# Two layers of cross attention and feed-forward on eight cores: the squared relu of layer 0 moves from ACT to DVE, with a new order on all engines

## The chip, the cores and the metric

The kernel runs on the 8 cores of one Trainium2 chip. The work is split by batch: every core computes the same program on its own share of x and of the context, and no core talks to another. The metric is the device time of the slowest core, in microseconds. All instructions of an engine run in the order in which the program lists them; the engines wait for each other by semaphores only.

## The reference, cut to what matters

x and the context are 64 sequences of 64 tokens with 128 features, fp32. Layer norm stands before every block, each block's output is added to x.

```python
x = x + L0_xattn(layernorm(x), ctx)   # 16 heads of 8, softmax over the 64 keys of the sequence
# layer 0's feed-forward, on y = layernorm(x), y_prev = y shifted by one token:
r     = sigmoid((mu_r * y + (1 - mu_r) * y_prev) @ W_r.T)
k     = (mu_k * y + (1 - mu_k) * y_prev) @ W_k.T
k_act = square(relu(k))               # the operation that the change moves
x = x + r * (k_act @ W_v.T)
x = x + L1_xattn(layernorm(x), ctx)   # as layer 0, with biases and an output projection
# layer 1's feed-forward: 8 experts, each token weighs its 2 best by softmax of router logits
w     = top-2 of softmax(y @ router.T + router_bias), zero elsewhere
act_e = (clip(up_e) + 1) * silu-like(min(gate_e, 7)),  gate_e, up_e = y @ gate_up_e + bias
x = x + sum over e of w_e * (act_e @ down_e + down_bias_e)
```

## The kernel before, in words

**Tiles.** A core holds 512 tokens: 4 tiles of 128 (two sequences each). An attention "run" i is one layer and one tile: runs 0 to 3 are layer 0, runs 4 to 7 layer 1. Everything is kept in SBUF after the loads at the start; x is updated in place in `early_sb` (seen as `x_all`).

**One run of attention.** DVE measures mean and variance (`measure_run`, L173, L175), POOL turns them into scale and shift by three small instructions (`attend_factor`, L179 to L184), ACT applies them (`apply_run`, L188). PE transposes (`turn_tokens`, L393), ACT copies (`copy_tokens`, L397), PE projects the queries (`project_queries`, L403), ACT copies them (`copy_queries`, L412, L414), PE forms the scores of all 16 heads in two PSUM banks (`scores`, L443). DVE takes each bank's row maxima (`find_max`, L451) and subtracts them (`shift`, L459); PE transposes each bank's result back (`turn_shifted`, L465); ACT takes the exponential (`exponentiate`, L473); PE multiplies by the values and row-of-ones (`mix_values`, L489); DVE divides (`normalise`, L497, L499). Keys come as block-diagonal copies: DVE and POOL build those of layer 0 (L305, L311, L322), ACT those of layer 1 (`build_second_keys`, L332, eight instructions). ACT also places the values (`place_values`, L355).

**Layer 0's feed-forward ("mix"), tile t.** `add_attention` and `measure_mix` on DVE, `mix_factor` on POOL, `apply_mix` on ACT, `turn_mix` on PE (L554), `copy_mix` on ACT (two copies, here and shifted by a token, L561, L562), `project_mix` on PE (four products, L570 to L573; k comes out transposed, r not). Then `activate_mix` on ACT: relu of k (L577) and tanh of r/2 (L578). Then `square_mix` on ACT (L582), `mix_kv` on PE (L587), and `finish_mix` on DVE (L592, L594), which adds the gated result to x. `measure_run` of run 4 + t reads that x.

**Layer 1's feed-forward.** 16 units: u = 8 g + e is expert e on half g (two tiles). PE's `gate_up_unit` (L744 to L746, six products: weights and tokens are split into a high and a low part; `split_hi` on ACT, L270, `split_lo` on POOL, L274) writes one of two banks. ACT takes silu and the biased up part (`activate_unit`, L757, L758); for units 0 to 3 it only drains the bank (`drain_unit`, L765, L766) and takes silu later, two units at a time (`activate_gates`, L772), as silu needs a table load (`load_silu`, L266) after which no exponential may follow. POOL clips (`clip_unit`, L778), DVE multiplies (`act_unit`, L787), PE multiplies by the down weights (`down_unit`, L803), DVE weighs with the router's weight and adds to x (`gather_unit`, L820, two instructions). The router: `route` on PE (L647), `rank_logits` (L660 to L666), `rank_experts` and `weigh_experts` (L682 to L700) on DVE; the exponential is ACT's for half 0 (`raise_first`, L671) and POOL's power for half 1 (`raise_logits`, L676). `turn_weights`, `copy_weights`, `sum_biases` and `add_biases` bring in the down biases. SP stores a half when its last gather is done (L848).

**What sets the order.** Each engine's list of steps is written out by hand, from L850 on for PE, then ACT, POOL and DVE. `hold_clock` is one small product of zeros on PE. The waits in the steps do not depend on the order; the lists decide alone which step a waiting step holds up behind it.

## Time and profile before

| | us |
|---|---|
| three runs | 78.2, 78.05, 77.94 (median 78.05) |
| the profiled execution's own time | 77.78 |
| span of its slowest core (core 7), first to last instruction | 76.0 |
| spans of the 8 cores | 75.4 to 76.0 |
| busy in the span: PE 67.4, PE's weight loads 52.6, DVE 61.0, ACT 54.0, POOL 41.5 | |

The own time lies 1.8 us above the span. The granted clock was full on this core throughout (2.4 GHz, the upper of TensorE's two levels). Inside the span, the loads fill the first 16 us, attention and layer 0's feed-forward run until about 47 us, the experts from there to 73.8 us, and the last store ends at 76.0 us.

### The profile page before, as it was taken

The numbers are of one execution on the slowest core, as the hardware profiler recorded it, in microseconds if no ns is written. First come the engines' busy times: TensorE is split into PE (matmuls) and PEld (weight loads), VectorE is DVE, ScalarE is ACT, GpSimd is POOL, SyncE is SP. The second block draws the span as 40 slices with busy tenths as digits, with TensorE's granted clock in tenths as the row PEclk, the third lists the DMA queues.
The fourth block names the chain that finished last, engine by engine and source line by source line (L and its number), as shares of the span: only waits on it lengthen the run. The fifth ranks groups of instructions, "written<-read, shape, count | busy, mean of one in ns | idle before, by whom it ended". The sixth has DMA issues, their size and how long they took to land. (4 is left out here: it accounts for less than half of the span.)

```text
span 76.0 us, 2536 instructions; the slowest of 8 cores (75.4 to 76.0 us)
## 1 busy us (share of the span) xinstructions
PE 67.4 (89%) x946; PEld 52.6 (69%) x946; DVE 61.0 (80%) x200; ACT 54.0 (71%) x146; POOL 41.5 (55%) x92
## 2 busy tenths in 40 slices
PE   3996999998996998889998988999998999999930
PEld 3874736856494783574864627987997999999720
DVE  3847979979998829895998899585877996999970
ACT  1603798999999989769585598599997756865300
POOL 7550899902305572967938876033887499742200
PEclk9999999999999999999999999999999999999999
DMA  0997049920000000000000000000000000020002
GB/s 1 196 206 251 23 71 344 347 104 0 9 4 4 0 0 13 0 0 0 9 0 0 9 0 0 0 9 0 0 0 0 13 0 0 0 69 4 0 0 69
DMA packets 1900, 3.33 MB, mean 44 GB/s; under 512 B 472, under 2 KB 1376, under 8 KB 1760
## 3 DMA queue, kind: packets, MB, share of 16 engines
q1 hardware_dynamic: 1600, 2.98, 13.3%
q10 hardware_dynamic: 288, 0.20, 1.1%
q8 instruction: 7, 0.11, 0.6%
q14 instruction: 5, 0.04, 0.2%
HBM read 2.91 MB, written 0.26 MB: 42 GB/s over the span
## 5 line engine op out<-in xcount | busy, mean ns | idle before, releaser
L451 DVE TENSOR_REDUCE neg_max<-score_bank 128x8 f32<-128x512 f32 x16 | 10.7, 684 | 1.9 <-PE score_bank L443 1.8
L778 POOL TENSOR_SCALAR up_one<-up_one 128x256 f32<-128x256 f32 x16 | 6.6, 412 | 9.2 <-ACT up_one L758 4.3
L459 DVE TENSOR_TENSOR shifted<-score_bank,neg_max 128x512 f32<-128x512 f32 x16 | 10.8, 683 | 0.2
L473 ACT ACTIVATE probs_t<-score_bank 128x512 f32<-128x512 f32 x16 | 9.4, 602 | 1.0 <-PE score_bank L465 0.6
L465 PE MATMUL score_bank<-early_sb,shifted 128*128 128x128 f32 x64 | 9.4, 275 | 0.0
L465 PEld LDWEIGHTS score_bank<-early_sb,shifted 128*128 128x128 f32 x64 | 7.3, 141 | 1.7 <-DVE shifted L459 0.8
L787 DVE SCALAR_TENSOR_TENSOR act_e<-silu,up_one 128x256 f32<-128x256 f32 x16 | 7.2, 463 | 1.2 <-ACT silu L772 0.7
L820 DVE SCALAR_TENSOR_TENSOR early_sb<-score_bank,w_tok,early_sb 128x128 f32<-128x128 f32 x22 | 6.7, 344 | 1.0 <-PE score_bank L803 0.6
L803 PE MATMUL score_bank<-w_down,act_e 128*128 128x128 f32 x44 | 6.9, 279 | 0.3 <-DVE act_e L787 0.3
L188 ACT ACTIVATE xn<-early_sb,attend_shift_by,attend_rstd 128x128 f32<-128x128 f32 x8 | 4.0, 498 | 4.1 <-POOL attend_shift_by L184 4.1
L489 PEld LDWEIGHTS o_bank<-v_bd,probs_t 128*32 128x32 f32 x512 | 5.1, 110 | 1.9 <-ACT probs_t L473 1.2
L332 ACT ACTIVATE k_second<-d_bank,masked_bk,keys_sb 128x512 f32<-128x512 f32 x8 | 6.2, 793 | 0.0
L803 PEld LDWEIGHTS score_bank<-w_down,act_e 128*128 128x128 f32 x44 | 5.8, 190 | 0.5 <-DVE act_e L787 0.5
L179 POOL TENSOR_TENSOR attend_var_eps<-attend_moments,eps 128x1 f32<-128x1 f32 x8 | 1.6, 194 | 8.3 <-DVE attend_moments L175 8.3
L489 PE MATMUL o_bank<-v_bd,probs_t 128*32 128x18 f32 x512 | 5.9, 187 | 0.0
L274 POOL TENSOR_TENSOR gu_lo<-w_gate_up,gu_hi 128x256 fp32r<-128x256 f32 x8 | 5.7, 730 | 0.0
L744 PE MATMUL score_bank<-xm_hi,gu_hi 128*128 128x256 f32 x16 | 5.1, 320 | 0.1
L744 PE MATMUL c_bank<-xm_hi,gu_hi 128*128 128x256 f32 x16 | 5.2, 322 | 0.0
L420 PE MATMUL score_bank<-zeros 128*128 128x256 f32 x8 | 3.8, 654 | 1.2 <-DVE zeros L213 1.2
L181 POOL TENSOR_TENSOR attend_rstd<-attend_var_eps,minus_half 128x1 f32<-128x1 f32 x8 | 4.5, 561 | 0.6
L443 PE MATMUL score_bank<-k_second,q_t 64*64 64x512 f32 x32 | 4.4, 614 | 0.2 <-ACT q_t L412 0.2
L745 PE MATMUL score_bank<-xm_lo,gu_hi 128*128 128x256 f32 x16 | 4.5, 282 | 0.0
(174 smaller groups left out, 196.5 us busy)
## 6 DMA issues: line engine op xcount, KB each, us to landing
w_gate_up<-in_gate_up SPq DMA_DIRECT2D x1, 1024.0 KB, 7.5
w_down<-in_down SPq DMA_DIRECT2D x1, 512.0 KB, 6.0
w_sq<-in_squares SPq DMA_DIRECT2D x1, 448.0 KB, 4.3
early_sb<-in_early SPq DMA_DIRECT2D x1, 256.0 KB, 5.5
out<-early_sb SPq DMA_DIRECT2D x2, 128.0 KB, 1.7
keys_sb<-in_keys_in SPq DMA_DIRECT2D x1, 192.0 KB, 5.2
keys_sb<-in_keys_in SPq DMA_DIRECT2D x1, 142.5 KB, 2.9
early_sb<-in_early ACTq DMA_DIRECT2D x1, 128.0 KB, 5.4
```

The costliest lines, as they stand in the source:

```text
L274: pool.tensor_tensor(gu_lo[:, gu_part(c)], gu_flat[:, gu_part(c)], gu_hi[:, gu_part(c)], ALU.subtract).then_inc(gu_lo_ready, 1)
L332: act.activation(k_second[:, :, :, h, :], d_bank[:].rearrange("p (t b k) -> p t b k", b=2, k=SEQ), ACT.Identity, bias=masked_bk[:, h:h + 1 ...
L451: dve.tensor_reduce(neg_max[:, i, s * HALF:(s + 1) * HALF], by_score(score_banks[i % 2][s][:]), AX.X, ALU.max, negate=True).then_inc(max_d ...
L459: dve.tensor_tensor(by_score(shifted[i % 2][:, s]), by_score(score_banks[i % 2][s][:]), neg_max[:, i, s * HALF:(s + 1) * HALF].unsqueeze(2 ...
L465: mm = pe.transpose(score_banks[i % 2][s][:, n * P:(n + 1) * P], shifted[i % 2][:, s, n * P:(n + 1) * P], ident[:])
L473: act.activation(probs_t[i % 2][:, s * PAIRS:(s + 1) * PAIRS, :], score_banks[i % 2][s][:].rearrange("p (n t) -> p n t", t=P), ACT.Exp, sc ...
L489: mm = pe.matmul(o_bank[tokens, 2 * VW * n:2 * VW * (n + 1)], probs_t[i % 2][:, n, tokens], v_bd[l][:, t, tokens.start // SEQ, n, 0:2 * VW ...
L744: pe.matmul(to, gu_hi[:, w_cols], xm_hi[:, tokens], start=True, stop=False)
L778: pool.tensor_scalar(up_one[k][:], up_one[k][:], LIMIT + 1.0, 1.0 - LIMIT, ALU.min, ALU.max).then_inc(clipped, 1)
L787: dve.scalar_tensor_tensor(act_e[k][:], silu[:, k], SILU_LIMIT, up_one[k][:], ALU.min, ALU.mult).then_inc(act_ready, 1)
L803: mm = pe.matmul(bank[:, tokens], act_e[k][:, tokens], w_down[:, e, :], start=True, stop=True)
L820: dve.scalar_tensor_tensor(xs, bank[:, j * P:(j + 1) * P], w_tok[g][:, j, e:e + 1], xs, ALU.mult, ALU.add).then_inc(gathered, 1)
```

## The change

`square_mix` goes from ACT to DVE: instead of an ACT activation with the function Square there is a DVE multiplication of `relu_k` with itself, both from SBUF. It waits for the relu alone, so it may run while ACT forms the tanh. Its output, its semaphore and the waits of all other steps stay as they are. No load, no store, no tile and no buffer changes.

```diff
-        def square_mix(act, t):
-            act.wait_ge(relu_done, t + 1)
-            act.activation(k_act[t][:], relu_k[t][:], ACT.Square).then_inc(k_act_ready, 1)
+        def square_mix(dve, t):
+            dve.wait_ge(relu_done, t + 1)
+            dve.tensor_tensor(k_act[t][:], relu_k[t][:], relu_k[t][:], ALU.mult).then_inc(k_act_ready, 1)
```

The four lists are reordered. What the prediction speaks of, before and after, in the order of each engine:

```
ACT, start
 before: copy_queries 0, apply_run 1, place_values 0, copy_tokens 1, apply_run 2, copy_queries 1, second_keys 0, second_keys 1, copy_tokens 2, exp 0,0
 after:  copy_queries 0, place_values 0, apply_run 1, apply_run 2, copy_tokens 1, second_keys 0, copy_queries 1, second_keys 1, second_keys 2, exp 0,0, copy_tokens 2
PE, start
 before: scores 0, hold, turn_tokens 1, project_keys 2, project_queries 1, hold, turn_shifted 0,0, turn_tokens 2, scores 1
 after:  scores 0, hold, hold, project_keys 2, turn_tokens 1, hold, project_queries 1, turn_shifted 0,0, scores 1, turn_tokens 2
PE, runs 2 and 3
 before: mix_values 1, scores 3, turn_mix 0, turn_shifted 2,0, turn_shifted 2,1, project_mix 0, mix_kv 0, turn_shifted 3,0, mix_values 2, turn_mix 1
 after:  mix_values 1, turn_shifted 2,0, turn_mix 0, scores 3, project_mix 0, turn_shifted 2,1, turn_shifted 3,0, mix_kv 0, turn_mix 1, mix_values 2
PE, tiles 2 and 3 of the mix
 before: turn_tokens 5, mix_kv 2, project_queries 5, turn_shifted 4,0, turn_shifted 4,1, scores 5, turn_mix 3, mix_values 4, project_mix 3, turn_tokens 6, turn_attention 0, turn_shifted 5,0, mix_kv 3, project_queries 6
 after:  turn_tokens 5, project_queries 5, mix_kv 2, turn_shifted 4,0, turn_mix 3, scores 5, turn_shifted 4,1, project_mix 3, turn_tokens 6, turn_shifted 5,0, mix_values 4, project_queries 6, mix_kv 3
DVE, the squares
 after:  find_max 3,0, shift 3,0, square 0, find_max 3,1, finish_mix 0, shift 3,1  |  measure_mix 2, square 1, set_biases
         find_max 4,0, shift 4,0, square 2, find_max 4,1, finish_mix 2  |  find_max 5,1, square 3, shift 5,1, normalise 4, finish_mix 3
ACT, around the silu table
 before: exp 6,1, copy_moe 1, exp 7,0, drain 0, copy_attention 2, exp 7,1, raise_first, load_silu, drain 1, gates 0
 after:  copy_moe 1, copy_attention 2, exp 7,0, exp 7,1, raise_first, load_silu, drain 0, drain 1, gates 0
PE, the same stretch
 before: turn_shifted 7,0, mix_values 6, gate_up 0, route 0, turn_attention 2, turn_shifted 7,1, gate_up 1, mix_values 7, project_out 2, gate_up 2
 after:  mix_values 6, turn_moe 1, turn_shifted 7,0, turn_attention 2, route 0, turn_shifted 7,1, project_out 2, gate_up 0, mix_values 7, gate_up 1, turn_attention 3, gate_up 2
PE, second half of the experts
 before: down 1, down 2, gate_up 6, turn_moe 2, down 3, down 4, turn_moe 3, gate_up 7, route 1, down 5, gate_up 8, down 6, gate_up 9, sum_biases 0, gate_up 10, down 7
 after:  down 1, turn_moe 2, down 2, gate_up 6, turn_moe 3, down 3, down 4, gate_up 7, route 1, gate_up 8, down 5, gate_up 9, gate_up 10, sum_biases 0, down 6
PE, end
 before: gate_up 15, down 12, turn_weights 1, down 13, sum_biases 1, down 14, down 15
 after:  gate_up 13, turn_weights 1, down 8, ..., gate_up 15, down 12, sum_biases 1, down 13, down 14, down 15
DVE, from the first pair of gates on
 before: act 0, act 1, add_projected 3, gather 0, measure_moe 3, act 2, gather 1, act 3, act 4, gather 2, gather 3, act 5, gather 4, act 6, rank_logits 1
 after:  act 0, act 1, add_projected 3, measure_moe 3, act 2, gather 0, act 3, gather 1, act 4, gather 2, gather 3, act 5, gather 4, act 6, rank_logits 1
```

Behind `weigh_experts` of half 1, DVE has the same set of steps in both kernels (act 8 to 15, gather 7 to 15, add_biases 1), in a slightly different order. Six `hold_clock` products stand in both. On POOL, `attend_factor` of runs 2, 3, 5 and 6 come one or two steps earlier, and `moe_factor 2` comes ahead of `clip 0`.

## Rows read from the trace of the kernel before

**Rows 1.** Busy time in stretches: start:end and length, busy (xinstructions), clock, DMA.
```profile
20.00:25.00 5.00, 4.27 (x85) 3.08 (x79) 4.58 (x12) 4.88 (x13) 1.00 (x3) 1.00 0.03 7
...
35.00:40.00 5.00, 5.00 (x101) 3.75 (x97) 4.61 (x13) 3.65 (x13) 3.67 (x9) 1.00 0.01 3
...
65.00:70.00 5.00, 5.00 (x45) 5.00 (x45) 4.90 (x16) 3.45 (x9) 2.29 (x6) 1.00 0.08 28
```
**Rows 2.** Timeline, 60 us to the end: start, length, engine, line, operation, names, idle before.
```profile
60.32 0.17 DVE L660 TENSOR_TENSOR logits<-score_bank,router_rows 128x16 f32<-128x16 f32 x1
...
61.11 3.13 POOL L676 TENSOR_TENSOR powers<-e_base,ranked 128x16 f32<-128x16 f32 x1 [0.17 <-DVE ranked L666]
...
64.28 0.17 DVE L694 TENSOR_REDUCE row_stat<-powers 128x2 f32<-128x16 f32 x1
...
64.89 1.16 DVE L787 SCALAR_TENSOR_TENSOR act_e<-silu,up_one 128x256 f32<-128x256 f32 x2
...
73.21 0.61 DVE L820 SCALAR_TENSOR_TENSOR early_sb<-score_bank,w_tok,early_sb 128x128 f32<-128x128 f32 x2
```
**Rows 3.** Instructions of tile k_act and of line 505, with min/median/max in ns, and waiters.
```profile
L582 ACT ACTIVATE k_act<-relu_k x4: 311/312/312, 23.3 to 37.5; 128x128 f32<-128x128 f32 x4
...
  PEld e_bank L587: 1.8, 3
...
L505 DVE TENSOR_TENSOR early_sb<-early_sb,attn x4: 260/282/291, 17.1 to 29.7; 128x128 f32<-128x128 f32 x4
```
**Rows 4.** Timeline around the first square, 22.9 to 23.7 us.
```profile
22.99 0.28 ACT L577 ACTIVATE relu_k<-e_bank 128x128 f32<-128x128 f32 x1
...
23.16 0.27 ACT L578 ACTIVATE tanh_r<-e_bank 128x128 f32<-128x128 f32 x1
23.32 0.31 ACT L582 ACTIVATE k_act<-relu_k 128x128 f32<-128x128 f32 x1
23.67 0.60 ACT L473 ACTIVATE probs_t<-score_bank 128x512 f32<-128x512 f32 x1
23.68 0.30 PEld L587 LDWEIGHTS e_bank<-w_sq,k_act 128*128 128x128 f32 x2 [0.92 <-ACT k_act L582]
```
**Rows 5.** Timeline, the early runs: apply_run 1, place_values 0, scores 1, scores 3.
```profile
8.97 0.49 ACT L188 ACTIVATE xn<-early_sb,attend_shift_by,attend_rstd 128x128 f32<-128x128 f32 x1 [0.37 <-POOL attend_shift_by L184]
...
9.37 1.59 ACT L355 COPY v_bd<-e_bank 64x256 f32<-64x256 f32 x4
...
12.52 1.09 PE L443 MATMUL score_bank<-k_first,q_t 64*64 64x512 f32 x8
...
19.75 1.09 PE L443 MATMUL score_bank<-k_first,q_t 64*64 64x512 f32 x8
```
**Rows 6.** The costliest groups, line by line: busy in all, mean ns of one, idle before.
```profile
L451 DVE TENSOR_REDUCE neg_max<-score_bank 128x8 f32<-128x512 f32 x16 | 10.7, 684 | 1.9 <-PE score_bank L443 1.8
...
L332 ACT ACTIVATE k_second<-d_bank,masked_bk,keys_sb 128x512 f32<-128x512 f32 x8 | 6.2, 793 | 0.0
```
**Rows 7.** Timeline, 29 to 55 us: scores 4, mix_kv 3, scores 7, silu's table, gates 1.
```profile
29.61 1.09 PE L443 MATMUL score_bank<-k_second,q_t 64*64 64x512 f32 x8 [0.23 <-ACT q_t L412]
...
37.87 0.30 PEld L587 LDWEIGHTS e_bank<-w_sq,k_act 128*128 128x128 f32 x2 [0.19 <-ACT k_act L582]
...
43.45 1.09 PE L443 MATMUL score_bank<-k_second,q_t 64*64 64x512 f32 x8
...
50.06 1.28 ACT L266 ACT_TABLE_LOAD   x1
...
54.37 0.67 ACT L772 ACTIVATE silu<-silu 128x512 f32<-128x512 f32 x1
```
**Rows 8.** Timeline: a long POOL instruction, a gather that waited, a long act.
```profile
52.85 0.45 POOL L179 TENSOR_TENSOR moe_var_eps<-moe_moments,eps 128x1 f32<-128x1 f32 x1
...
56.03 0.61 DVE L820 SCALAR_TENSOR_TENSOR early_sb<-score_bank,w_tok,early_sb 128x128 f32<-128x128 f32 x2 [0.43 <-PE score_bank L803]
...
57.34 0.64 DVE L787 SCALAR_TENSOR_TENSOR act_e<-silu,up_one 128x256 f32<-128x256 f32 x1 [0.37 <-POOL up_one L778]
```

246 lines of the change are left out of this document (123 added, 123 removed).

## The prediction, written before the changed kernel was run

> **What bounds the kernel now.** I read the per-core spans first (they agree within 0.6 us, so one core stands for all), then the busy time in stretches, then the timeline, and last the waits. The chain of waits was of little use: it holds only the last three DVE steps. The stretches show that no single engine is the bound throughout. From 20 to 25 us ACT is busy 4.88 of 5.00 and DVE 4.58; from 35 to 40 us PE's column is full and DVE has 4.61, but PE's weight loads have only 3.75, so PE's column there is pipeline time that a later start could partly swallow; from 65 to 70 us the weight loads are full and DVE has 4.90 [rows 1].
>
> The timeline of the end decides more. The router's second half is ranked on DVE at 60.32, POOL raises its power from 61.11 for 3.13 us, DVE takes the result at 64.28, starts the next act unit at 64.89, and from there works without a gap worth naming until its last gather, which starts at 73.21 and ends at 73.82 [rows 2]. What DVE does in those 8.93 us is the same set of steps in both kernels. So the end is "start of the power + 3.13 + 0.65 + 8.93", plus 2.2 us for the store, and the question is when the second ranking starts. Everything earlier matters only as far as it moves that.
>
> **The change part by part.**
>
> *The square itself.* ACT loses four squares of 312 ns [rows 3]. On ACT the relu starts at 22.99, the tanh 0.17 later, the square 0.16 after that, and the next instruction 0.35 later [rows 4]; without the square that next one could start after about the 0.16 of a plain step, so ACT gets back 0.2 to 0.35 us per tile, 0.8 to 1.4 in all. DVE gains four instructions. The nearest row is line 505, also 128x128 from two SBUF operands: 282 ns [rows 3]. Four cost DVE at most 4 x 0.33 = 1.3, and nothing where DVE waited anyway. The latency is nearly equal: the relu ends at 23.27, a DVE square of 0.28 started 0.05 later ends at 23.60, against 23.63 on ACT [rows 4]. So the moved operation by itself moves PE's start of mix_kv by nothing if DVE is free, and later by up to one 684 ns instruction [rows 6] if it is not. Before, PE's loads waited 1.8 us in three places for k_act [rows 3]; that is what the order hides, not the new engine: after, two transposes stand between project_mix 0 and mix_kv 0, and project_queries 5 ahead of mix_kv 2. Bounds of this part: 1.3 lost (DVE full) to 1.8 gained (all three waits go); by the sum below it nets to near 0.
>
> *The early order.* place_values 0 goes ahead of apply_run 1. It took 1.59 us for its four copies, and can only start at about 9.2, when the values are projected; so apply_run 1 moves from 8.97 to about 10.7, its result from 9.46 to 11.2 [rows 5], and turn_tokens 1 follows at about 11.45, behind project_keys 2. One second-key step of 0.79 us [rows 6] then stands ahead of copy_queries 1. Adding the copies and products in turn, scores 1 comes at 13.0 instead of 12.52, and scores 3 (also behind a transpose of run 2 and the second turn of the mix) at about 20.9 instead of 19.75 [rows 5]: 1.2 late. In return ACT has done two more second-key steps (1.6 us) by then. The walk through the mix lets the two even out: with those steps done, ACT reaches activate_mix 0 at 23.3 (before 22.99 [rows 4]) and mix_kv 1 and scores 4 stand 0.1 to 0.3 late (scores 4 before: 29.61 [rows 7]). Bounds: 0 to 1.2 late; I take 0.2.
>
> *Tiles 2 and 3.* There DVE is the bound (4.61 of 5.00 in rows 1, plus two squares). Adding DVE's steps from the first maximum of run 4 on, at 0.60 to 0.68 per 512-wide step [rows 6] (one that waits for nothing starts before the last has ended) and 0.28 to 0.33 per 128-wide one [rows 3], mix_kv 3 comes at 37.9, as before (37.87 [rows 7]): the 0.2 is made good because project_queries 5 no longer waits behind mix_kv 2. turn_attention 0 and project_out 0 now stand behind scores 6 and no longer hold it, and scores 7 comes at 43.1 instead of 43.45 [rows 7]: 0.35 early.
>
> *Around the silu table.* drain 0 moves behind the table load and two gate_up products move behind run 7's transposes, so exp 7,1 is no longer held by drain 0. I get the load at about 48.9 instead of 50.06 [rows 7]. But one more drain stands behind it, which takes back some 0.75 us, and gate_up 2, which needs drain 0's bank, now waits some 0.6 us. gates 1 then ends at about 54.65 instead of 55.04 [rows 7]: 0.4 early.
>
> *From gates 1 to the ranking.* DVE: before, act 2 to act 6 was five acts and four gathers and took from gates 1 at 55.04 [rows 7] to 60.32 [rows 2], of which 0.43 was waiting for a down product and 0.37 for a clip [rows 8], which leaves 4.45 of work. After, gather 0 stands in the same stretch as well (0.61 [rows 8] and a gap), and turn_moe 2 and 3 come one down unit earlier, so that the route no longer follows a PE wait. 54.7 + 4.45 + 0.65 = 59.8 if no wait is left, 60.3 if half a microsecond of them stays. Against 60.32 [rows 2] that is 0 to 0.55 early.
>
> *The end.* sum_biases 1 loses its short wait for the copied weights. It costs nothing and brings nothing: PE's last down products waited for DVE and not for it.
>
> **The sum.** The ranking comes 0.35 (gates 1) to 0.8 earlier by the walk; I take 0.6, nearer to the PE side, where route 1 comes out almost 1 us early. Span 76.0 - 0.6 = 75.4; own time 77.78 - 0.6 = 77.2; the median of the runs stands 0.27 above the profiled execution, so 78.05 - 0.6 = 77.45 us. My steps are added over 40 us of four coupled queues, and an error of 0.5 us in it would not surprise me.
>
> **The shared port.** Two rows of the trace show DVE and POOL in each other's way. The POOL step of line 179 took 0.45 us at 52.85, beside two acts of DVE that read two SBUF operands, and an act took 0.64 at 57.34 with POOL clipping; their like take 0.19 and 0.41 [rows 8]. Four additions of line 505 were not slowed, the longest took 291 ns [rows 3]. The Trainium skill (SBUF — State Buffer, "Who interferes with whom") says of this that a DVE instruction with two SBUF inputs contends with a GpSimd instruction that reads SBUF, and that the later one waits for the whole of the earlier. By that rule the ACT square was free of it and the DVE square is not, since relu_k is read twice; rows 8 agree with it, and the one addition that ran beside a POOL power was as short as the others.
>
> **The rivals.**
> - A, slower: the early delay stays. ACT and DVE are both above 90% from 20 to 25 us [rows 1], so the 1.2 us by which scores 3 is late may not be made good, as DVE then gets its maxima late and cannot work ahead. It decides at scores 4: if that is late by 0.8 or more, everything behind is. With the 0.35 and 0.2 that the later parts bring, the ranking is 0.4 to 0.7 late: 78.6. Against it: ACT has two steps in hand.
> - B, the port: three squares lie beside a POOL instruction, and each of them costs the 0.23 to 0.26 by which the two of rows 8 ran over, in a stretch where DVE is the bound. 3 x 0.25 = 0.75 eats the gain: 78.1 at most with POOL's own loss.
> - C, no change: the gain reaches PE but not DVE, since act 6 waits for its clip and gather 4 for its down unit as before, and the power starts at 61.1 again: 78.0.
> - D, more: all of the k_act waits (1.8) and the rest of the rearranged ones go, and the ranking comes 1.3 early: 76.75. For it: PE's weight loads were only 75% busy in the middle [rows 1]. Against: DVE was not.
> - That the square doesn't run beside the tanh at all, since DVE is in a 512-wide step when the relu ends, is likely for at least one tile and changes little where something else stands before mix_kv.
>
> **How the numbers follow.** Forecast 0.47 (its own range 77.1 to 77.8), D 0.12, B and C together 0.18 (half of it within 0.3%), A 0.23. A measurement of this kernel tells about 0.3%, 0.23 us, from no change. Faster: 0.47 + 0.12 + 0.03 = 0.62; within: 0.16; slower: 0.22. The range runs from D's 76.7 to A's 78.7.
>
> **What would show it right or wrong.** The power on POOL should start at 60.3 to 60.7 (before 61.11), and the last DVE gather end 12.7 us behind that start. scores 1 and 3 should be late (13.0, 20.9), scores 4 within 0.3 of 29.61, scores 7 at 43.1, the table load near 48.9. The squares should take 0.28 us; 0.4 or more beside a POOL instruction is B. If scores 4 is 0.8 late, A; if the power starts early and DVE still ends at 73.8, my reading of the end is wrong. The forecast fails also if PE, not DVE, is what the second ranking waits for.

## The result, and the profile after

| | before | after |
|---|---|---|
| median of the runs of the comparison | 78.07 us | 78.83 us (78.63 to 79.67, 4 runs) |
| ratio of after to before | | 1.0127, 95% interval 1.0099 to 1.0156 |
| the profiled execution's own time | 77.78 us | 79.67 us |
| spans of the 8 cores in it | 75.4 to 76.0 us | 76.3 to 77.9 us |

The change makes the kernel slower by 1.3%, where 0.8% faster was forecast. Every ratio in this document compares only executions in which no die ran slower than the other at a lower granted clock, as now and then happens with every kernel, and e10 and e12 had only one such execution each and have no ratio.

The longest span of after, core 0's 77.9 us, belongs to one of two cores (core 2, 77.4, is the other) on which everything from scores 3 on is 0.5 us later than on the rest. The rows of core 0 show why: two of the four steps with which DVE scales the mix weights stand beside POOL's `build_keys`, and each pair of them takes 1.31 and 1.28 us where it takes 0.47 on core 3.

```profile
12.80 1.31 DVE L245 TENSOR_SCALAR w_mix<-w_sq,keys_sb 128x128 f32<-128x128 f32 x2
12.99 2.04 POOL L322 TENSOR_TENSOR k_first<-keys,keys_sb 128x512 f32<-128x512 f32 x2
14.04 1.28 DVE L248 TENSOR_SCALAR w_mix<-w_sq,one_less_mu 128x128 f32<-128x128 f32 x2
```

No core of before has such a pair. I come back to it at the end of the experiments. I read core 7 of after (76.7 us) beside core 7 of before (76.0), which needs one correction: scores 0, the first product of the attention, started at 9.12 us in before and at 8.55 in after on this core.

```profile
9.12 0.66 PE L443 MATMUL score_bank<-k_first,q_t 64*64 64x512 f32 x4
```
```profile
8.55 1.09 PE L443 MATMUL score_bank<-k_first,q_t 64*64 64x512 f32 x8
```

So a time of after that equals one of before is 0.57 us later, counted from scores 0.

The end first, as the forecast rests on it. Timeline of after, core 7, from the second ranking to the last gather; each line is start, length, engine, line, operation, names and the idle time before it.

```profile
60.30 0.16 DVE L660 TENSOR_TENSOR logits<-score_bank,router_rows 128x16 f32<-128x16 f32 x1
...
61.12 3.14 POOL L676 TENSOR_TENSOR powers<-e_base,ranked 128x16 f32<-128x16 f32 x1 [0.17 <-DVE ranked L666]
...
63.98 0.61 DVE L820 SCALAR_TENSOR_TENSOR early_sb<-score_bank,w_tok,early_sb 128x128 f32<-128x128 f32 x2 [0.22 <-PE score_bank L803]
...
64.50 0.17 DVE L694 TENSOR_REDUCE row_stat<-powers 128x2 f32<-128x16 f32 x1
...
70.46 0.71 PE L722 MATMUL o_bank<-bias_alpha,w_tok_t 8*128 8x128 f32 x4
...
71.10 0.52 PEld L803 LDWEIGHTS score_bank<-w_down,act_e 128*128 128x128 f32 x4
...
71.85 0.61 DVE L820 SCALAR_TENSOR_TENSOR early_sb<-score_bank,w_tok,early_sb 128x128 f32<-128x128 f32 x2 [0.52 <-PE score_bank L803]
...
72.84 0.52 PEld L803 LDWEIGHTS score_bank<-w_down,act_e 128*128 128x128 f32 x4 [0.78 <-DVE act_e L787]
...
73.93 0.61 DVE L820 SCALAR_TENSOR_TENSOR early_sb<-score_bank,w_tok,early_sb 128x128 f32<-128x128 f32 x2
```

Against [rows 2] the ranking and the power start at the same time (60.30 and 61.12, before 60.32 and 61.11): of the 0.6 us that I wanted there, nothing arrived, and counted from scores 0 the ranking is 0.55 us late (51.75 instead of 51.20). And the last gather starts 12.81 us behind the power instead of 12.10. This second part is new. DVE takes the power's result at 64.50, 0.24 us after the power's end (before 64.28, 0.04 after it), as it had waited 0.22 us for down 6 ahead of 63.98. It then waits 0.52 us for down 13 (ahead of 71.85), and PE forms the bias sum (line 722) in between, at 70.46, when down 13 could have run.

Next the early and the middle places, against [rows 5] and [rows 7]: place_values 0, the two normalisations behind it, scores 1, scores 3, scores 4, scores 7, the table load and the second pair of gates.

```profile
8.66 1.61 ACT L355 COPY v_bd<-e_bank 64x256 f32<-64x256 f32 x4 [0.63 <-PE e_bank L345]
...
10.30 0.88 ACT L188 ACTIVATE xn<-early_sb,attend_shift_by,attend_rstd 128x128 f32<-128x128 f32 x2
...
12.46 1.09 PE L443 MATMUL score_bank<-k_first,q_t 64*64 64x512 f32 x8
...
20.46 0.66 PE L443 MATMUL score_bank<-k_first,q_t 64*64 64x512 f32 x4
...
29.37 0.66 PE L443 MATMUL score_bank<-k_second,q_t 64*64 64x512 f32 x4
...
43.60 0.66 PE L443 MATMUL score_bank<-k_second,q_t 64*64 64x512 f32 x4
...
49.41 1.28 ACT L266 ACT_TABLE_LOAD   x1
50.71 0.20 ACT L266 ACTIVATE warm<-eps 128x1 f32<-128x1 f32 x1
50.82 0.46 ACT L765 ACTIVATE silu<-c_bank,gate_bias 128x256 f32<-128x256 f32 x1
...
54.44 0.69 ACT L772 ACTIVATE silu<-silu 128x512 f32<-128x512 f32 x1
```

By these times scores 3 is 0.7 us late (20.46 against 19.75), scores 4 is 0.24 early, scores 7 is 0.16 late, the load is 0.65 early (49.41 against 50.06), and gates 1 start 0.07 late (54.44 against 54.37). Counted from scores 0 of this core, scores 3 is 1.28 late, scores 4 0.33 late, scores 7 0.72 late, the load 0.08 early and gates 1 0.64 late. The drain of unit 0, at 50.82, now stands behind the load.

Last the squares: the tile k_act (durations in ns, minimum, median, maximum), and the timeline of DVE and POOL around the fourth square. In it `x2` is a pair of instructions in one line; the second split of the first pair starts at 36.74.

```profile
L582 DVE TENSOR_TENSOR k_act<-relu_k x4: 292/293/876, 23.0 to 36.7; 128x128 f32<-128x128 f32 x4
```
```profile
36.05 1.43 POOL L274 TENSOR_TENSOR gu_lo<-w_gate_up,gu_hi 128x256 fp32r<-128x256 f32 x2
...
36.75 0.88 DVE L582 TENSOR_TENSOR k_act<-relu_k 128x128 f32<-128x128 f32 x1
...
37.90 1.41 POOL L274 TENSOR_TENSOR gu_lo<-w_gate_up,gu_hi 128x256 fp32r<-128x256 f32 x2
...
38.63 0.28 DVE L592 SCALAR_TENSOR_TENSOR mix_out<-tanh_r,e_bank 128x128 f32<-128x128 f32 x1
...
38.95 0.51 DVE L594 SCALAR_TENSOR_TENSOR early_sb<-mix_out,early_sb 128x128 f32<-128x128 f32 x1
...
39.49 0.29 DVE L173 BATCH_NORM_STATS2 attend_stats<-early_sb 128x6 f32<-128x128 f32 x1
```

Three squares took 0.29 us, the fourth 0.88. It reads SBUF twice and runs into the POOL pair of splits that ends at 37.48; it ends at 37.63. The second instruction of finish_mix 3, also with two SBUF operands, runs into the pair that ends at 39.31, takes 0.51 instead of 0.29, and ends at 39.46. Both end 0.15 us behind POOL's end. PE waits for k_act nowhere any more (1.8 us in [rows 3]).

**One clock for all kernels.** Two executions of one kernel start differently by up to 1 us or so, as loads land. Counted from scores 0 the new order runs alike on nearly every core, so this table compares the kernels. Each number is a start in us behind the start of scores 0, worked out from the traces as the median of the 8 cores; "silu" is the first instruction behind the table load, "rank" is rank_logits of half 1, "last" the last gather. Where I say below that the load comes at a time in this clock, it is the column "silu". The experiments' names are explained below.

```
                        scores3  scores4  mix_kv3  meas_run7  scores7  silu   gates1  rank   last   ratio to before
before                   10.95    20.81    29.07    30.27     34.65   42.57  45.59   51.53  64.42
after                    11.91    20.83    29.21    30.95     35.06   42.17  45.90   51.76  65.39   1.0127
e1  square on ACT        11.91    21.29    29.87    31.57     35.67   42.78  46.51   52.37  66.01   1.0201
e2  old order, DVE sq.   10.77    20.43    29.04    30.23     34.43   42.34  45.36   51.31  64.20   1.0006
e3  biases later         11.91    20.83    29.21    30.95     35.06   42.17  45.90   51.76  64.97   1.0048
e4  square 3 from PSUM   11.91    20.82    29.21    30.90     35.01   42.12  45.85   51.82  65.35   1.0115
e5  old tail             11.91    20.82    29.21    30.95     35.06   42.17  45.91   51.77  64.68   1.0026
e6  POOL moved           11.91    20.82    29.21    30.39     34.59   42.13  45.86   51.84  65.36   1.0112
e7  e5 and e6            11.91    20.82    29.21    30.39     34.59   42.13  45.87   51.83  64.65   1.0037
e16 e7, split 6, 7 apart 11.91    20.83    29.21    30.39     34.60   41.70  45.43   51.42  64.24   0.9985
e13 e7, old from scores7 11.91    20.83    29.21    30.39     34.60   43.04  46.06   52.24  64.89   1.0052
e14 e2, new from scores7 10.63    20.30    28.91    30.11     34.31   41.55  45.28   51.13  64.05   1.0003
e15 e14, split 7 moved   10.90    20.57    29.19    30.38     34.58   41.81  45.55   51.40  64.32   0.9992
```

In before, e2, e14 and e15 the numbers of one column differ by up to 0.7 us between cores, with the time at which scores 0 itself could start, so a difference of 0.2 us between one of them and a kernel of the new order is not a finding. On the two cores of before on which scores 0 started last (3 and 7, at 9.03 and 9.12), which are also the last to finish, the ranking stands at 51.2 and the last gather at 64.09; against these two after is 0.55 and 1.29 us late. The lengths between two columns do not depend on the start: from scores 4 to scores 7, for instance, it is 13.84 us on both of these cores and by the medians. With the new start the times repeat to 0.1 us up to the second gates, but for a core or two on which the mix weights meet `build_keys`. Each ratio is to runs of before on the same chip: e1 to e4 shared one, and so did e5 to e8, e9 to e12, e13 and e14, e15 and e16.

### The profile page after: what moved, and what is told of

It reads as the page before. It is cut to its first block and busy times, and to the rows that moved or that the text cites. A ratio compares the mean times of both kernels' runs of the same rounds, so it can differ in the third digit from the quotient of the medians.

```text
span 77.9 us, 2536 instructions; the slowest of 8 cores (76.3 to 77.9 us)
## 1 busy us (share of the span) xinstructions
PE 68.8 (88%) x946; PEld 52.7 (68%) x946; DVE 64.1 (82%) x204; ACT 53.5 (69%) x142; POOL 41.6 (53%) x92
## 3 DMA queue, kind: packets, MB, share of 16 engines
q1 hardware_dynamic: 1600, 2.98, 12.7%
## 5 line engine op out<-in xcount | busy, mean ns | idle before, releaser
L746 PE MATMUL score_bank<-xm_hi,gu_lo 128*128 128x256 f32 x16 | 4.5, 282 | 0.0
```

## The experiments

**The move and the order, apart.** e1 keeps the order of after and puts the square back on ACT behind activate_mix; e2 keeps the order of before and moves only the square.

```diff
 e1, from after                            e2, from before
-square_mix(dve, t)                       -square_mix(act, t)
+activate_mix(act, t); square_mix(act, t) +square_mix(dve, 0)  behind shift 3,0;  (dve, 1) ahead of normalise 3
                                          +square_mix(dve, 2)  behind find_max 4,1; (dve, 3) behind find_max 5,1
```

> The changed kernel's order on all engines, but the square stays an ACT activation behind the tanh. Changed kernel: 1.013 of before; its square of tile 3 took 0.88 us on DVE beside a POOL split_lo that had started 0.01 us earlier, and the last addition of finish_mix 3 took 0.51 instead of 0.29 beside the next one. Theory 'port' (the place on DVE costs, the order does not): square 3 costs DVE nothing, measure_run 7 comes 0.4 to 0.9 us earlier than in the changed kernel (39.5), but the end is set behind it, so 0.995 to 1.005 of before. Theory 'order' (the loss lies in the order of the end): measure_run 7 may be earlier, but the time stays at 1.008 to 1.015, as the last gathers are late for another reason. If ACT is what bounds the middle, 1.015 to 1.02.

> The order of before on all engines, with the square alone moved to DVE: square 0 behind shift 3,0, square 1 ahead of normalise 3, square 2 behind find_max 4,1, square 3 behind find_max 5,1. Theory 'port': square 3 falls at about 37.7, beside POOL's two add_bias of 0.45, and takes 0.4 to 0.7; measure_run 7 is 0.3 to 0.7 late and the time 1.002 to 1.008. Theory 'order': the single move is worth nothing either way, 0.998 to 1.002, since three squares lie where DVE waited or PE did not need them. If the move as such is good (ACT gets 0.2 to 0.35 us per tile back): 0.990 to 0.998.

Measured: e1 79.47 us, ratio 1.0201 (1.0153 to 1.0248); e2 77.91 us, ratio 1.0006 (0.9982 to 1.0029). So the loss comes with the order, on whichever engine the square is. In the old order the move is worth nothing that can be measured; its fourth square met only the last 0.17 us of a split there and took 0.32 us (core 1). In the new order it is worth 0.62 us: the table's e1 row stands 0.46 us behind after at scores 4 and 0.6 from measure_run 7 on. I read this as the new order having less room on ACT between 20 and 29 us; that reading was not tested.

e1 also says whose the port is. With the square on ACT, the second instruction of finish_mix 3 still meets a split and takes 0.80 to 0.82 us on every core instead of 0.29. Timeline of e1, core 6:

```profile
38.65 1.43 POOL L274 TENSOR_TENSOR gu_lo<-w_gate_up,gu_hi 128x256 fp32r<-128x256 f32 x2
...
39.41 0.82 DVE L594 SCALAR_TENSOR_TENSOR early_sb<-mix_out,early_sb 128x128 f32<-128x128 f32 x1
```

**The end.** e3 is after with two steps of PE exchanged; e5 is after with the old lists behind the ranking (PE from gate_up 7, ACT from activate_unit 7, DVE from rank_logits 1).

```diff
 e3
-sum_biases(pe, 1)
 down_unit(pe, 13)
+sum_biases(pe, 1)
```

> The changed kernel with one step moved: PE's sum_biases 1 stands behind down_unit 13 again instead of ahead of it. Theory 'order': down 13 starts about 0.6 us earlier (70.4 instead of 71.1), gather 13 no longer waits 0.52 us, act 15 stands behind it on DVE and gains the same, and 0.4 of the 0.72 to 1.0 us lost at the end comes back: 1.006 to 1.009 of before. Theory 'port': the end only passes on what was lost around run 7, and DVE's backlog hides the biases: no change against the changed kernel, 1.011 to 1.015.

> The kernel after, but with the lists of the kernel before from the ranking of half 1 on: PE from gate_up 7, ACT from activate_unit 7, DVE from rank_logits 1. Nothing is left out of the computation. Theory 1 (the end loses by its own order, sum_biases 1 ahead of down 13 and the down units behind later gate_ups): from rank_logits 1 to the last gather it takes 12.9 us again instead of 13.6, and the ratio to before is 1.001 to 1.005; what is left over 1 is the 0.2 to 0.3 us by which the ranking itself is late against the start of the attention. Theory 2 (the end is late since what reaches it from the middle is late or in another phase, and the tail's order is innocent but for sum_biases 1): the ratio stays at 1.008 to 1.013, not below the 1.005 of the run in which only sum_biases 1 was moved.

Measured: e3 78.38 us, 1.0048 (1.0026 to 1.007); e5 78.18 us, 1.0026 (0.9992 to 1.0061). From the ranking to the last gather the table gives before 12.89, after 13.63, e3 13.21 and e5 12.91 us. So the tail of after costs 0.72 us by its own order. 0.42 of it is the bias sum in front of down 13, and 0.30 goes with the rest of the tail's order on the three engines, of which the late down 6 is the part that the timeline shows. In the timeline of e3 (core 7) the gather of unit 13 no longer waits, it stands in one line with that of unit 12, and the sum runs beside it.

```profile
69.72 0.98 PEld L803 LDWEIGHTS score_bank<-w_down,act_e 128*128 128x128 f32 x8
...
70.64 1.31 DVE L820 SCALAR_TENSOR_TENSOR early_sb<-score_bank,w_tok,early_sb 128x128 f32<-128x128 f32 x4
...
70.82 0.52 PEld L722 LDWEIGHTS o_bank<-bias_alpha,w_tok_t 8*128 8x128 f32 x4
...
73.43 0.61 DVE L820 SCALAR_TENSOR_TENSOR early_sb<-score_bank,w_tok,early_sb 128x128 f32<-128x128 f32 x2
```

**The port.** e4 changes only square 3: it multiplies k from its PSUM bank with relu_k from SBUF (relu(k) times k is the same square), and so has one SBUF operand, but it now waits for the tanh too. e6 adds new places for POOL's splits 5, 6 and 7, so that none lies beside finish_mix 3 and POOL is idle at the last step of rank_logits 0.

```diff
 e4
-dve.tensor_tensor(k_act[3][:], relu_k[3][:], relu_k[3][:], ALU.mult)
+dve.wait_ge(tanh_done, 4)
+dve.tensor_tensor(k_act[3][:], MIX_BANKS[3][:, COL_K], relu_k[3][:], ALU.mult)
 e6, POOL, on top of e4
-split_lo 4, split_lo 5, attend_factor 7, add_bias 2, split_lo 6, moe_factor 0, moe_factor 1, moe_rest 0, moe_rest 1, split_lo 7, add_bias 3
+split_lo 4, attend_factor 7, split_lo 5, add_bias 2, moe_factor 0, split_lo 6, split_lo 7, moe_factor 1, moe_rest 0, moe_rest 1, add_bias 3
```

> The changed kernel with square 3 alone formed as relu(k) from SBUF times k from PSUM (the same value), so that this DVE instruction has one SBUF input; it waits for the tanh, too, as that reads the same bank. Theory 'port' (two SBUF inputs against a POOL instruction that reads SBUF): square 3 takes 0.29 us instead of 0.88, starts up to 0.15 later, and measure_run 7 is 0.3 to 0.5 us earlier. What of this reaches the end tells where the loss lies: all of it 1.006 to 1.008 of before, nothing (the loss is the order of the end, and act 6 waits for its clip) 1.011 to 1.014. If the square is long for another reason, it stays at 0.6 or more.

> The kernel after with square 3 formed from PSUM and SBUF (k from its bank times relu_k, behind the tanh) and with four of POOL's weight splits at other places: split_lo 5 behind attend_factor 7, split_lo 6 and 7 behind moe_factor 0, so that POOL is idle when DVE finishes mix tile 3 and when it ranks half 0. Nothing is left out. Theory 1 (a DVE instruction with two SBUF inputs waits for a whole POOL instruction in progress): finish_mix 3's second instruction takes 0.29 us instead of 0.51 to 0.81, square 3 0.29, measure_run 7 starts 0.4 to 0.7 us earlier after the first scores than in after, the first step of rank_logits 0 that took long is back at its short length (rank_logits 0 0.3 shorter). Whether the end follows: theory 1a, the gain reaches the power on POOL in part, ratio to before 1.005 to 1.010; theory 1b, it is lost in ACT's unbroken stretch from the table load to gates 1 (gates 1 no earlier), ratio 1.011 to 1.014 as after. Rival, theory 2 (these DVE steps were long for a cause of their own): lengths unchanged, ratio 1.012.

Measured: e4 78.83 us, 1.0115 (1.0077 to 1.0154); e6 78.97 us, 1.0112 (1.0079 to 1.0144): neither helps. In e4 the square is at 0.29 us, and all of it is lost two steps later: with DVE 0.4 us earlier, the second instruction of finish_mix 3 (here line 598, core 6) meets nearly the whole of a split.

```profile
37.52 1.42 POOL L274 TENSOR_TENSOR gu_lo<-w_gate_up,gu_hi 128x256 fp32r<-128x256 f32 x2
...
38.27 0.81 DVE L598 SCALAR_TENSOR_TENSOR early_sb<-mix_out,early_sb 128x128 f32<-128x128 f32 x1
```

It ends at 39.08, again 0.14 behind POOL's end at 38.94. In e6 both steps are short, and measure_run 7 and scores 7 come 0.5 us earlier in the table (30.39 and 34.59). Yet the load stays at 42.13. Two splits now stood in front of moe_factor 1: on core 7 its input was ready 0.25 us earlier behind scores 0 than in after, and it started 0.21 us later, and with it everything up to moe_rest 1 and the routing.

**Both, and the splits placed until nothing waits for them.** e7 is e5 and e6 together. e9 is e7 with split_lo 7 behind add_bias 3; e16 has it behind moe_factor 1.

```diff
 POOL from moe_factor 0
 e7:  moe_factor 0, split_lo 6, split_lo 7, moe_factor 1, moe_rest 0, moe_rest 1, add_bias 3
 e9:  moe_factor 0, split_lo 6, moe_factor 1, moe_rest 0, moe_rest 1, add_bias 3, split_lo 7
 e16: moe_factor 0, split_lo 6, moe_factor 1, split_lo 7, moe_rest 0, moe_rest 1, add_bias 3
```

> Both of the two edits together: the old tail, and POOL's splits moved with square 3 from PSUM. Nothing is left out. If the two costs are separate and each is real: the tail takes 12.9 us again and the ranking comes 0 to 0.5 us earlier than in after, ratio to before 0.996 to 1.003. If POOL's gain is lost ahead of gates 1: as the run with the old tail alone, within 0.001.

> The kernel after with the old tail, square 3 from PSUM, and POOL's splits placed once more: split_lo 5 behind attend_factor 7, split_lo 6 behind moe_factor 0, split_lo 7 behind add_bias 3 (the run before had 6 and 7 together behind moe_factor 0, and there moe_factor 1 started 0.63 us late, two splits being in its way, and set_down_bias took 0.46 us beside moe_rest 0). Nothing is left out. Theory 1 (the 0.46 us gained at scores 7 were lost to that queueing on POOL only): moe_factor 1 is back, the table load and gates 1 come 0.3 to 0.45 us earlier after scores 0 than in after (41.8 and 45.5 us instead of 42.16 and 45.89), the ranking 51.4 instead of 51.8, ratio to before 0.996 to 1.000. Rival (the load waits for something else, such as POOL's lock on rank_logits 0 or the chain exp 6,1 - mix_values 6 - normalise 6): load at 42.1 again, ratio 1.003.

> The new order up to the ranking, the old tail, square 3 from PSUM, split_lo 5 behind attend_factor 7, 6 behind moe_factor 0 and 7 behind moe_factor 1, so that gate_up 0 (which waits for all splits) no longer waits as it did with split_lo 7 behind add_bias 3 (0.6 us), and moe_factor 1 isn't behind two splits. Nothing is left out. Theory 1 (the port's cost at square 3 and finish_mix 3, 0.55 us at measure_run 7, is a cost of the kernel after that reaches the end once nothing on POOL takes it back): load at 41.5 to 41.8, gates 1 at 45.3 to 45.5 and the ranking at 51.2 to 51.4 us after scores 0, ratio 0.998 to 1.001 against 1.003 with the old tail alone. Theory 2 (it is lost anyway between scores 7 and gates 1): gates 1 at 45.7 or later, ratio 1.002 to 1.004.

Measured: e7 78.18 us, 1.0037 (1.0008 to 1.0066); e9 78.72 us, 1.0089 (1.0065 to 1.0113); e16 78.24 us beside 78.31 of before, 0.9985 (0.995 to 1.0021). In e9 the load does come early (41.70), but gate_up 0 waits for all eight splits, and the last one is now too late. Timeline of e9, core 0:

```profile
48.35 0.72 POOL L274 TENSOR_TENSOR gu_lo<-w_gate_up,gu_hi 128x256 fp32r<-128x256 f32 x1
...
49.22 0.36 PE L748 MATMUL c_bank<-xm_hi,gu_hi 128*128 128x256 f32 x1 [0.38 <-POOL gu_lo L274]
```

e16 has neither queue, and there the gain of 0.55 us at measure_run 7 arrives: gates 1 at 45.43, the ranking at 51.42 and the last gather at 64.24, against 45.91, 51.77 and 64.68 of e5. The times of the whole kernel are too coarse to show this step by themselves: the intervals of e5 (0.9992 to 1.0061) and e16 overlap, and the two ran on different chips. It rests on the traces, where the cores of a run, but for one of e16, agree within 0.07 us. Timeline of e16, core 4, where it was lost before:

```profile
36.32 1.43 POOL L274 TENSOR_TENSOR gu_lo<-w_gate_up,gu_hi 128x256 fp32r<-128x256 f32 x2
...
37.20 0.29 DVE L586 TENSOR_TENSOR k_act<-e_bank,relu_k 128x128 f32<-128x128 f32 x1
...
38.13 0.74 POOL L274 TENSOR_TENSOR gu_lo<-w_gate_up,gu_hi 128x256 fp32r<-128x256 f32 x1
...
38.89 0.29 DVE L598 SCALAR_TENSOR_TENSOR early_sb<-mix_out,early_sb 128x128 f32<-128x128 f32 x1
```

The square runs beside a split for 0.29 us without waiting, since one of its operands is in PSUM; finish_mix 3 starts 0.02 us behind POOL's end. e9's ratio is worse than its first four cores would make it (ranking at 51.68, last gather at 64.5 us behind scores 0 on three of them): on the other four, TensorE's granted clock was lower behind the ranking. For one of them, core 7, by stretches (the columns are those of [rows 1]):

```profile
56.00:60.00 4.00, 3.73 (x34) 3.56 (x32) 3.42 (x12) 3.43 (x12) 2.41 (x7) 1.00 0.02 4
60.00:64.00 4.00, 4.00 (x31) 3.72 (x31) 3.23 (x17) 1.99 (x6) 3.53 (x2) 0.91 0.00 2
64.00:68.00 4.00, 4.00 (x32) 4.00 (x32) 3.90 (x15) 3.01 (x8) 2.08 (x5) 0.81 0.10 33
```

The clock is the number ahead of the last two, as a mean over the stretch and a share of 2.4 GHz: 1.00 is the upper of TensorE's two levels throughout, 0.91 and 0.81 lie between the two. The engine was busy 3.73 of 4.00 us in the stretch before the clock fell. All of e9 to e12 ran on one chip and show it. The chip alone is not the cause: before did not lose time there (78.01 us), and e16, on the same chip, kept the full clock in these stretches on core 4. I take from these four only what stands ahead of the ranking.

**The stretch around the silu table.** Three runs meant for it missed, by my edits. e8 is e7 with the old lists of PE and ACT there, e10 is e9 with those of DVE too, e12 is e10 with the old start. e11 is e9 with the old start alone.

```diff
 e8, PE and ACT        +gate_up 0 ahead of route 0, drain 0 between exp 7,0 and exp 7,1, mix_values 6 behind turn_shifted 7,0
 e10, DVE as well      +find_max 7,0, shift 7,0, find_max 7,1, shift 7,1, set_down_bias, normalise 6, rank_logits 0
 e11                   +PE up to project_mix 0, ACT up to second_keys 6, DVE up to measure_mix 1 as before
```

> As the run before it, and also with PE's and ACT's order of the kernel before around the silu table (gate_up 0 ahead of route 0, drain 0 between exp 7,0 and exp 7,1, gate_up 1 ahead of mix_values 7). Nothing is left out. Theory 1 (the new order there brings the table load forward by 0.65 us but hands all of it back, since drain 0 then stands behind the load and ACT works without a gap up to gates 1): gates 1 and the ranking come at the same time within 0.15 us, the table load 0.4 to 0.6 later, ratio as the run before it within 0.002. Theory 2 (the new order there does bring something, my forecast's 0.4 us): this run is slower than the one before it by 0.004 or more. Theory 3 (the new order there costs): faster by 0.002 or more.

> The kernel of the run before, with the lists of the kernel before around the silu table on PE, ACT and, this time, DVE too (in the run with PE and ACT alone, DVE's normalise 6 stood ahead of shift 7,1 and waited 1.65 us for mix_values 6, which PE now had behind turn_shifted 7,0 — so that run measured a mismatch of two lists and not the order). Nothing is left out. From scores 7 to the load before took 7.91 us and after 7.11, from the load to gates 1 before 3.02 and after 3.73, in sum 10.93 and 10.84. Theory 1 (the new order there hands back what it gains): load 0.6 to 0.8 us later than in the run before it, gates 1 and the ranking within 0.15 us, ratio within 0.002 of it. Theory 2 (it brings my forecast's 0.4): slower by 0.004 or more. Theory 3: it costs, faster by 0.002 or more.

> The kernel of the first run of this group, with the lists of the kernel before up to the first mix tile (PE up to project_mix 0, ACT up to build_second_keys 6, DVE up to measure_mix 1). Nothing is left out. scores 3 stands 1.2 us earlier, at 10.7 us after scores 0. Theory 1 (my step: the early delay is made good but for 0.2 us by the walk through the mix): mix_kv 3 at 29.0 instead of 29.2, ratio 0.001 to 0.003 lower than the first run's. Theory 2 (nothing stays of it, DVE being the bound between): mix_kv 3 within 0.05 us, same ratio. Theory 3 (the new middle is built on the second keys that ACT has done early, and fits only that start): mix_kv 3 later by 0.2 or more, slower.

> Both at once: the new order is left only between the first mix tile and scores 7, with the square on DVE and POOL's splits moved; start, table stretch and tail are those of the kernel before. Nothing is left out. If the parts add up, its ratio is that of the first run plus the two differences that the second and third show, within 0.002. It is also the test whether any part of the new order beats the old one: below 0.998 if my middle steps (tiles 2 and 3, scores 7 0.35 us early) are right, 1.000 to 1.002 if the middle brings nothing.

Measured: e8 81.42 us, 1.0431 (1.0387 to 1.0475); e10 82.11 and e12 82.41 us, without a ratio; e11 78.97 us, 1.0122 (1.0092 to 1.0152). None decides what it was sent for. In e8 normalise 6 stands ahead of shift 7,1 on DVE while PE has mix_values 6 behind turn_shifted 7,0: DVE waited 1.58 us for mix_values 6 (1.83 on one core), and shift 7,1 behind it. In e10 and e12 the gate_up 0 that PE issues early waits for the late split. Timeline of e10, core 0:

```profile
48.31 0.73 POOL L274 TENSOR_TENSOR gu_lo<-w_gate_up,gu_hi 128x256 fp32r<-128x256 f32 x1
...
49.15 0.19 PEld L748 LDWEIGHTS c_bank<-xm_hi,gu_hi 128*128 128x128 f32 x1 [1.21 <-issue]
49.18 0.35 PE L748 MATMUL c_bank<-xm_hi,gu_hi 128*128 128x256 f32 x1 [1.14 <-POOL gu_lo L274]
```

Behind it stand route 0 and the transposes of run 7, so the load came at 44.3 us behind scores 0 instead of 41.7. e11 says a little: its scores 3 stand 0.4 to 1.2 us earlier behind scores 0 than with the new start, and yet mix_kv 3 comes at 29.58 (median of the cores, 29.00 to 29.74) where it is 29.21 with the new start. So it does not help the new middle to start earlier, which seems fitted to the new start (theory 3). On five of its cores the mix weights also met `build_keys`, which makes this run a weak witness.

e13 and e14 cut the kernel in two at scores 7 with lists that fit. e13 is e7 up to there and the old lists, all four, behind; e14 is e2 up to there, then the new lists up to the ranking and the old tail.

```diff
 e13  PE scores 7 | ACT copy_queries 7 | POOL add_bias 2   | DVE measure_moe 1 : new up to here, old behind
 e14  PE scores 7 | ACT copy_queries 7 | POOL moe_factor 1 | DVE measure_moe 1 : old up to here, new behind
```

> The new order up to scores 7 (with split_lo 5 behind attend_factor 7, the square on DVE, square 3 from PSUM), and from scores 7 on all four lists of the kernel before, POOL's too, so that split_lo 7 stands ahead of moe_rest 0, in time for the gate_up 0 that PE then issues ahead of route 0. Nothing is left out. scores 7 stands at 34.6 us after scores 0, from there to the ranking before took 16.87 us. Theory 1 (the two stretches are independent, and the new one around the table is worth no more than the old): the ranking at 51.45, ratio to before 0.999 to 1.003. Theory 2 (the new order around the table was worth the 0.4 us of my forecast): the ranking at 52.1 or later, ratio above 1.006. Theory 3 (the new lists ahead of scores 7 leave something behind for the rest, split_lo and exp in another phase): the table load more than 8.1 us behind scores 7.

> The other half: the kernel before with the square on DVE up to scores 7, from there the new order up to the ranking of half 1, and then the tail of the kernel before. Nothing is left out. scores 7 stands at 34.4 us after scores 0 (as in the run with the square alone on DVE), from there to the ranking the kernel after took 16.70 us against 16.87 of before. Theory 1 (the new order around the table hands back its gain): the ranking at 51.1 to 51.3, ratio 0.997 to 1.001, the same within 0.003 as the move of the square alone. Theory 2 (it brings 0.4 us of its own): the ranking at 50.8 or earlier, ratio below 0.996. Theory 3 (it costs): ratio 1.003 or more, by gate_up 0 waiting for split_lo 7 or drain 0 for the load.

Measured: e13 78.36 us, 1.0052 (1.0035 to 1.0069); e14 77.90 us, 1.0003 (0.9982 to 1.0024). e14 against e2 is the test of my step: from scores 7 to the first silu instruction 7.24 us instead of 7.91, from there to gates 1 3.73 instead of 3.02. The load comes 0.67 us earlier, and the way from it to gates 1 is 0.71 us longer. From scores 7 to the ranking it is 16.82 against 16.88. The new order around the table is worth nothing, in a kernel where nothing else is changed. e13 shows that the halves are not independent: with the new lists ahead, measure_moe 1 comes 0.7 us later behind scores 7 than in e2, and the old lists have turn_moe 1 in front of run 7's transposes; the load came 8.44 us behind scores 7.

**A third meeting on the port.** In after and in e14 the last step of rank_logits 0 is long. I had put that down to split_lo 7, and expected below accordingly; the trace of e14 (core 3) shows that it is the step behind it, add_bias 3 (line 384), which starts 0.01 us ahead of DVE's step and ends 0.03 before it does.

```profile
47.71 0.73 POOL L274 TENSOR_TENSOR gu_lo<-w_gate_up,gu_hi 128x256 fp32r<-128x256 f32 x1
48.39 0.46 POOL L384 TENSOR_TENSOR early_sb<-early_sb,bo_rows 128x128 f32<-128x128 f32 x1
```

e15 is e14 with split_lo 7 behind moe_factor 1, which moves add_bias 3 forward too (to 47.80, where it ends before DVE's step).

```diff
-moe_factor 1, moe_rest 0, moe_rest 1, split_lo 7, add_bias 3
+moe_factor 1, split_lo 7, moe_rest 0, moe_rest 1, add_bias 3
```

> The kernel with the old order up to scores 7 and the new one up to the ranking, with one edit: split_lo 7 behind moe_factor 1, into a gap of 1.1 us on POOL, instead of behind moe_rest 1, where it lay beside rank_logits 0 (0.90 us long, 0.59 without). Nothing is left out. Theory 1 (the lock on rank_logits 0 holds up raise_first and so the load, and ACT works without a gap from there to gates 1): rank_logits 0 0.59 us long, load and gates 1 0.15 to 0.3 us earlier, ranking up to 0.25 earlier, ratio to before 0.996 to 0.999. Theory 2 (the exponential of run 7 sets the load, and the 0.3 us of rank_logits 0 lie beside it): load within 0.05, ratio 1.000.

Measured: 78.21 us beside 78.31 of before, 0.9992 (0.9961 to 1.0022). The last step of rank_logits 0 (core 3) in e14 and then in e15:

```profile
48.41 0.48 DVE L666 TENSOR_TENSOR ranked<-logits,row_stat 128x16 f32<-128x16 f32 x1
```
```profile
48.50 0.17 DVE L666 TENSOR_TENSOR ranked<-logits,row_stat 128x16 f32<-128x16 f32 x1
```

0.31 us shorter, and the load is as far behind scores 7 as before (7.23 against 7.24): theory 2. So this meeting costs nothing, as the load does not wait for it.

**A meeting at the start, that no run removes.** The four steps of scale_mix_weights (lines 245 and 248) each read one tile in SBUF and a factor for each row, and take 0.28 us. On core 0 of after, where `build_keys` of POOL (1.04 us each) runs beside them, two of them take 1.09 and 1.08 us and end 0.08 behind POOL's ends. Such a pair stands on two cores of after, on one each of e3, e9, e10 and e12 and on three of e11, and on no core of before, e2, e14 and e15, where POOL has the old list at the start. With the new start it makes everything from scores 3 on 0.45 to 0.5 us later; a single long step, as in e1, e5 to e9, e13 and e16, costs 0.1 us there at most. As the time of the kernel is that of its slowest core, it matters: core 0 had the longest span of after. How often it strikes in the executions that were not traced is not known.

## Why the prediction was wrong, step by step

In the table after ends 0.97 us behind before; 0.71 goes with the old tail (e5), another 0.44 with the port and POOL's order (e5 to e16), and what is left, 64.24 against 64.42 (64.09 on the two cores that start last), is no difference that this clock can tell. The gain of 0.6 us that I had forecast did not exist, and two costs that I had set at nothing or in a rival were real.

Taken stretch by stretch, the forecast and the table compare like this; minus is a gain, in us. My 0.6 is spread as I wrote it: 0.2 late at scores 4, 0.35 early at scores 7, 0.4 early at gates 1, 0.6 early at the ranking.

| stretch | forecast | measured |
|---|---|---|
| scores 0 to scores 4 | +0.2 | +0.02 (+0.33 on the cores that start last) |
| scores 4 to mix_kv 3 | -0.2 | +0.12 |
| mix_kv 3 to scores 7 | -0.35 | +0.27, without the port (e6) -0.20 |
| scores 7 to the load | -0.8 | -0.81 |
| load to gates 1 | +0.75 | +0.71 |
| gates 1 to the ranking | -0.2 | -0.08 |
| ranking to the last gather | 0 | +0.74 |

Two steps failed: "Tiles 2 and 3", the way from scores 4 to scores 7, by 0.94 us in its two rows, and the end by 0.74.

- **"The end": failed.** I wrote that sum_biases 1 costs nothing as "PE's last down products waited for DVE and not for it", and that the same set of DVE steps ends 12.7 us behind the start of the power. I looked only at the wait that it loses, not at what is queued behind it. It went in front of down 13, whose gather DVE was waiting for: 0.42 us (e3). I counted steps on DVE and did not walk the down units on PE, several of which stand behind a later gate_up than before; down 6, behind gate_up 10 and the first bias sum, is such a case, and the old lists bring all of it back (e5). In the terms of my sum, "3.13 + 0.65" was 4.06 us on core 7 (from 61.12 to the next act unit at 65.18), and "8.93" was 9.36. In all 0.72 where I had 0.
- **"From gates 1 to the ranking": right as a stretch.** My working puts 5.1 us of work behind the end of gates 1; on core 7 it was 5.17 (from 55.13 to 60.30; 5.28 before). The 0.6 us were not there since gates 1 themselves came late. Rival C has the power at 61.1, and it started at 61.12, but that is luck: C had act 6 wait for its clip and gather 4 for its down unit, and in after neither waits. DVE waits at act 4 and at gather 3 (below), and the time agrees only since scores 0 was 0.57 us earlier on this core. C also left out the tail, so its 78.0 is not the time.

```profile
57.22 0.43 DVE L787 SCALAR_TENSOR_TENSOR act_e<-silu,up_one 128x256 f32<-128x256 f32 x1 [0.26 <-POOL up_one L778]
57.56 0.60 DVE L820 SCALAR_TENSOR_TENSOR early_sb<-d_bank,w_tok,early_sb 128x128 f32<-128x128 f32 x2
58.47 0.61 DVE L820 SCALAR_TENSOR_TENSOR early_sb<-score_bank,w_tok,early_sb 128x128 f32<-128x128 f32 x2 [0.30 <-PE score_bank L803]
```

- **"Around the silu table": right as a stretch.** I had the load 0.8 us nearer to scores 7 and the drain behind it taking back 0.75; measured are 0.81 and 0.71. ACT works from the load to gates 1 without a gap, so that everything moved behind the load adds its full length (e14). The 0.4 us that I kept for gates 1 were not made here: 0.35 of them is what I had carried over from scores 7.
- **"Tiles 2 and 3": failed, and the largest.** I wanted 0.55 us between scores 4 and scores 7, and the new order lost 0.39 there. mix_kv 3 at 37.76 (37.9 forecast, 37.87 before) looks right on core 7, but scores 0 was 0.57 us earlier there; by the medians it is 0.14 late. 0.46 of the 0.94 are the two waits on the port (e6), which this step of mine left out and which I had only in rival B. The other 0.48 are a gain that I had and that did not come: 0.32 at mix_kv 3, where I added up DVE's steps too short, and the rest behind it. There I had scores 7 held by turn_attention 0 and project_out 0. Without the port scores 6, from which these two were taken away, does come early, 9.24 us behind scores 4 instead of 9.75 (medians of the cores, from the traces), but scores 7 comes at 13.77 instead of 13.84: ahead of it PE waits for run 7's tokens, which come by finish_mix 3 and measure_run 7, as it did in before. Line of e6, core 7:

```profile
41.72 0.33 PE L393 MATMUL c_bank<-early_sb,xn 128*128 128x128 f32 x1 [0.24 <-ACT xn L188]
```

- **Rival B, the port: right mechanism, wrong place and size.** I had three squares at 0.25 each. One square met a split and paid 0.59; another 0.22 was paid by a step that I had not counted, the second instruction of finish_mix 3, which reads SBUF twice in before as well and meets no split there. The bound could have been taken from the splits of before, which take 0.73 us: who waits stays until the other ends. And the meetings belong to the new order more than to the moved square, as finish_mix 3 pays 0.8 with the square on ACT (e1).
- **The skill's rule.** The measured pairs first: the DVE steps with two SBUF operands end 0.14 to 0.15 us behind the split's end, whether that makes 0.51, 0.81 or 0.88 us of them, and the square with one operand in PSUM takes 0.29 beside a split. The Trainium skill (SBUF — State Buffer, "Who interferes with whom") says that a DVE instruction with two SBUF inputs contends with a GpSimd instruction that reads SBUF, and that the later of the two is blocked for the whole of the earlier. The trace agrees for these pairs. It does not for every POOL instruction: in before one addition of two SBUF operands started 0.23 us behind a power of 0.55 us and took 0.29 us, so it ended before the power did. I had weighed the rule and then priced it by the mean of two rows at 0.23 and 0.26, not by the length of what is waited for.
- **The square itself: right.** The moved operation is worth nothing in the old order (e2, 1.0006), within my bounds of 1.3 lost and 1.8 gained; the k_act waits of PE went.
- **The early order, rival A: right that it is made good.** Counted from scores 0 of core 7, scores 1 is 0.51 us late (0.48 forecast), scores 3 1.28 late (1.15 forecast) and scores 4 0.33 late (0.2 forecast, and A wanted 0.8). That scores 4 came at 29.37, within the 0.3 us of 29.61 that I had set, is owed to the earlier scores 0. Rival A's price of 78.6 is near the measured time, but its mechanism did not occur. Rival D fell with the rest.
- **The sign that I had set.** I had written that the last gather should end 12.7 us behind the power's start. It ended 13.4 behind it, so my reading of the end is what failed.

What stays open: which of DVE's steps ahead of mix_kv 3 I had too short, which steps of the tail make up its other 0.30 us, how much of the loss the meeting of the mix weights with `build_keys` adds on the slowest core, and why the granted clock fell behind the ranking in e9 to e12.

## What to carry to other kernels

When a list is reordered, look at each moved instruction for what now stands behind it, not only for the wait that it loses; near the end of a kernel, where everything is on the path, 0.4 us hung on one exchange of two steps. A step that is brought forward past a wait is a gain only if the engine has a gap behind it: where it works without one up to the next hand-over, as ACT from the table load to gates 1, what is moved behind comes back at full length. And an operation moved to DVE with two SBUF operands should be drawn against POOL's list, with the length of the POOL instruction as its price; moving it may only hand the meeting to the next such step (e4), so all of them have to be placed together (e6, e9 and e16 are three placings, and only the last was free of a new queue). Before times of two kernels are compared on one core, look whether the first common step started at the same time: here a difference of 0.57 us made three late places look right.
